# Third layer's position bias in blocks of 64 keys, with routing, sums, tables and step sizes moved

## What was changed

- **Layer 3's bias matmuls.** The table `near16` holds the high part on partitions 0 to 63 and the low part on 64 to 127, for 64 keys; its stationary operand `twice` is two 64-column identities on top of each other, so one matmul adds both parts. Each 128-key block is done as two halves that write PSUM partitions 0 to 63 and 64 to 127. The bias is taken relative to distance 0, so only keys at a distance need the extra rows.
- **Tables.** The matmul over `onehot`, its copy (now with the value at distance 0 subtracted) and the store stand at the end of layer 2's expert pass; SP waits for them before it issues the `y1` loads. `near16` is filled by two ACT copies before the third dense projection's eviction, its low half by two POOL operations; the far rows by DVE at the head of the layer.
- **Routing.** `TC` and `TN` move into DVE's spreading loop of layer 2, the exponentials to ACT's end of that loop, `CT`, the sums and the counts one sequence earlier. `WB` of sequence b moves from sequence b+1 to behind `S2.4` of b, `WH` of b+1 to behind `S2.6` of b, and `low_weights` ahead of POOL's other work.
- **Sums.** DVE adds the two expert outputs; PE only transposes.
- **Step sizes** of tiles 32 to 63: from DVE to POOL, at tiles 12 to 18.

```diff
@@ steps
-        EXTRA = {(-1, "S1", 7): [("TC", 0)], (0, "S2", 3): [("TN", 0)], (0, "S2", 4): [("CT", 0)], (0, "S2", 5): [("EX", 0), ("EX", 1)],
-                 (2, "S1", 2): [("RC", 0)], (2, "S1", 6): [("TE", 0)],
-                 (1, "S2", 5): [("XT", 0)], (2, "S2", 5): [("XT", 1)]}
+        EXTRA = {(-1, "S1", 7): [("CT", 0)], (0, "S2", 5): [("XT", 0)], (1, "S1", 4): [("RC", 0)], (1, "S2", 5): [("XT", 1)],
+                 (2, "S1", 4): [("TE", 0)]}
-                        if (kind, i) == ("O", 0) and b >= 1:
-                            steps.append(("WB", b - 1, b))
-                        if (kind, i) == ("S2", 2) and 0 <= b < BATCH:
-                            steps.append(("WH", b, b))
+                        if (kind, i) == ("S2", 4) and 0 <= b < BATCH:
+                            steps.append(("WB", b, b))
+                        if (kind, i) == ("S2", 6) and 0 <= b < BATCH - 1:
+                            steps.append(("WH", b + 1, b))
@@ attn_pe, S2 of layer 3
-                                n = BAND if kb == 0 else P
                                 for j in range(2):
-                                    a = (2 * j + kb) * SEQ + kb * P
-                                    for part in range(2):
-                                        mm = pe.matmul(out_[:, a:a + n], ident16[:, :], band16[:, part, g * HH + 2 * pr + j, 0:n],
-                                                       start=False, stop=(part == 1))
+                                    for half in range(2):
+                                        at = P * kb + P // 2 * half
+                                        a, n = (2 * j + kb) * SEQ + at, min(P, SEQ - at)
+                                        mm = pe.matmul(out_[half * P // 2:(half + 1) * P // 2, a:a + n], twice,
+                                                       near16[:, g * HH + 2 * pr + j, 0:n], start=False, stop=True)
@@ attn_act, layer 3, before high(2)
+                act.wait_ge(tabs_in, 32)
+                for i in range(2):
+                    heads = slice(i * HEADS // 2, (i + 1) * HEADS // 2)
+                    act.activation(near16[:, heads, :], near32[:, heads, ::-1], ACT.Copy).then_inc(rows_ready, 1)
@@ attn_dve, layer 2, spreading loop
+                if l == 1:
+                    if c < 2:
+                        route1_choose(dve, c + 1)
+                    elif c == 2:
+                        route1_near(dve)
@@ attn_pool, layer 2, round of b
+                    if 0 <= b < BATCH:
+                        low_weights(pool, b)
                     if b == -1:
                         route1_both(pool)
+                        route1_sums(pool)
+                    elif b == 0:
+                        route1_totals(pool)
                     elif b == 1:
-                        route1_sums(pool)
                         route1_place(pool)
-                    elif 2 <= b < BATCH:
+                    elif b < BATCH:
                         route1_dispatch(pool, b - 2)
-                    if 0 <= b < BATCH:
-                        low_weights(pool, b)
@@ moe_pe / moe_dve
-                pe.wait_ge(*MOE.at("y_in%d" % c, 32))
+                pe.wait_ge(*MOE.at("y_sum", c + 1))
                 for t in range(4):
-                    for k in range(2):
-                        mm = pe.matmul(ps[:, c, t * P:(t + 1) * P], y1[k][:, 4 * c + t, :], ident, start=(k == 0), stop=(k == 1))
+                    mm = pe.transpose(ps[:, c, t * P:(t + 1) * P], y1[0][:, 4 * c + t, :], ident)
+            for c in range(NCH):
+                dve.wait_ge(*MOE.at("y_in%d" % c, 32))
+                a_, b_ = (y1[k][:, 4 * c:4 * c + 4, :] for k in range(2))
+                dve.tensor_tensor(a_, a_, b_, ALU.add).then_inc(MOE["y_sum"], 1)
@@ l3_dve, and l3_pool after tile i
-                if i in (10, 12):
-                    step_sizes(i // 2 - 3)
+                if i in (12, 16):
+                    pool.tensor_tensor(quarter(dt3, q), quarter(dt3, q), quarter(sp3, q), ALU.add).then_inc(M["pool_step"], 1)
+                elif i in (14, 18):
+                    pool.tensor_tensor(quarter(du, q), quarter(dt3, q), quarter(uc, q), ALU.mult).then_inc(M["du"], 1)
```

More of the change, by code:

```diff
@@ L751, in attn_act @@
             act.wait_ge(*A.at("bq_done", 1))
-            if l == 2:
-                act.wait_ge(rows_ps, 1)
-                act.activation(rows_sb, pair(2)[0:HEADS, :], ACT.Copy, scale=8.0).then_inc(rows_ready, 1)
             def high(n):
@@ L836, in attn_dve @@
             dve.wait_ge(*A.at("bq_done", 2))
+            step = lambda ins: dve_step(dve, ins)
+            step(dve.memset(neg_max, 0.0))
+            if l == 2:
+                dve.wait_ge(rows_out, 32)
+                step(dve.tensor_copy(b_far[:, 0, :], bias_q[:, :, WIN - 1]))
+                step(dve.tensor_scalar(b_far[:, 1, :], bias_q[:, :, WIN - 1], WC("far_rows"), None, ALU.mult))
+                step(dve.tensor_copy(b_hi16[:, :, :], b_far[:, :, :]))
+                step(dve.tensor_tensor(b_far[:, :, :], b_far[:, :, :], b_hi16[:, :, :], ALU.subtract))
+                rows = neg_max[:, 1, :, :].rearrange("p g (h r) -> p g h r", r=STRIP)
+                for k in range(2):
+                    step(dve.tensor_copy(rows[:, :, :, 1 + 2 * k], b_hi16[:, k, :].rearrange("p (g h) -> p g h", g=G4)))
+                    ins = dve.tensor_copy(rows[:, :, :, 2 + 2 * k], b_far[:, k, :].rearrange("p (g h) -> p g h", g=G4))
+                    step(ins) if k == 0 else ins.then_inc(band_ready, 1)
             def low(n):
@@ L960, in attn_pool @@
             assert made[0] == ALL_ZEROED
+            if l == 2:
+                pool.tensor_tensor(twice, ident16[:, 0:P // 2], ident16[:, P // 2:], ALU.add).then_inc(A["v_zeroed"], 1)
+                pool.wait_ge(*A.at("v_zeroed", ALL_ZEROED + 1))
+                for i in range(2):
+                    heads = slice(i * HEADS // 2, (i + 1) * HEADS // 2)
+                    low = near16[P // 2:, heads, :]
+                    pool.wait_ge(rows_ready, 2 + i)
+                    pool.tensor_tensor(low, near32[P // 2:, heads, ::-1], low, ALU.subtract).then_inc(A["v_zeroed"], 1)
+                pool.wait_ge(*A.at("v_zeroed", ALL_ZEROED + 3))
             pool.wait_ge(*A.at("v_done", 4))
@@ L1226, in route1_place @@
                 step(ins) if d < 32 else ins.then_inc(MOE["m_in"], 1)
-            step(pool.tensor_tensor(first1, end, tiles1, ALU.subtract))
+        def route1_place(pool):
+            step = route1_step(pool)
+            run, total, before_ = runs1[1], counts_of(1), counts_of(0)
+            step(pool.tensor_tensor(first1, ends_of(3), tiles1, ALU.subtract))
             step(pool.tensor_scalar(first1, first1, float(P), None, ALU.mult))
@@ L1358, in moe_act @@
                     act.activation(e1_sb[n % 4], ps[:, 7, 0:P], ACT.Copy).then_inc(MOE["eo"], 1)
+            act.wait_ge(rows_ps, 1)
+            act.activation(base_row[0:HEADS, :], pair(2)[0:HEADS, 0:1], ACT.Copy, scale=-8.0).then_inc(base_done, 1)
+            act.wait_ge(base_done, 1)
+            act.activation(rows_sb, pair(2)[0:HEADS, :], ACT.Identity, scale=8.0, bias=base_row[0:HEADS, :]).then_inc(rows_ready, 1)
             for c in range(NCH):
```

161 lines of the change are left out of this document (75 added, 86 removed).

## The program it belongs to

```python
xn = _layernorm(x)
s = attn(xn); g = silu(ffn(xn)); x = x + s * g
# layer 1: gated linear recurrence; dense fp8 ffn
# layer 2: attention, 16 heads of 8 channels, binarized weights;
#          ffn: top-2 of 8 experts, softmax over near-maximal scores
# layer 3: attention, 16 heads, with a bias by distance:
position_bias = rel_bias[bucket(mem - ctx)]     # 32 buckets, constant from distance 64 on
scores = q @ k.T / sqrt(8) + 8.0 * position_bias
#          ffn: 3 x 128 hidden, integer weights
# layer 4: selective scan, 16 states x 256 channels; ffn: top-2 of 8 experts with capacity
```

## Where the time went without the edit

| | us |
|---|---|
| median of 3 runs (lowest to highest) | 991.57 (990.63 to 996.0) |
| the profiled execution | 993.26 |
| its span, first to last instruction | 991.5 |
| PE busy / DVE / ACT / POOL in the span | 784.5 / 703.8 / 480.4 / 368.9 |
| mean granted TensorE clock | 0.892 |

### Profiler output for the unedited kernel

One profiled execution on the slowest core, in us unless ns is written; L12 is line 12 of the kernel. 1 busy time (PEld: TensorE's weight loads), 2 busy tenths in 40 slices (PEclk: granted clock), 3 DMA queues, 4 the chain that ended last, 5 costly groups with the idle time before them and its releaser, 6 DMA issues.

```text
span 991.5 us, 13685 instructions
## 1 busy us (share of the span) xinstructions
PE 784.5 (79%) x4872; PEld 400.4 (40%) x4872; DVE 703.8 (71%) x1361; ACT 480.4 (48%) x699; POOL 368.9 (37%) x368
## 2 busy tenths in 40 slices
PE   5883795867988996857999998987464678788787
PEld 2331451323435765423555554453121344444344
DVE  2989478656755662586777751268589889889997
ACT  4465352645784443442555563255533245454463
POOL 0000201447662552020000000001797868888860
PEclk9997795777898997885999998978779889999999
DMA  9300000000024113510000000022346525445351
GB/s 364 162 1 0 4 0 1 2 6 29 29 69 134 38 34 91 182 43 1 2 1 2 2 3 1 0 85 69 101 158 189 169 70 205 147 170 177 132 173 43
DMA packets 44339, 76.56 MB, mean 77 GB/s; under 512 B 8479, under 2 KB 30472, under 8 KB 43248
## 3 DMA queue, kind: packets, MB, share of 16 engines
q1 hardware_dynamic: 39952, 67.96, 20.9%
q0 software_dynamic: 4320, 7.72, 2.3%
HBM read 59.83 MB, written 17.01 MB: 78 GB/s over the span
## 4 chain that ended last, share of the span: by engine, by line
PE 45%; DVE 21%; issue 15%; ACT 11%; POOL 5%; DMA 1%; DVEq 0%; SPq 0%; POOLq 0%; ACTq 0%
DVE band L1955 5%; PE ps L743 5%; PE ps L731 4%; DVE arena L1948 4%; PE ps L723 3%; PE ps L290 3%; PE ps L712 2%; ACT arena L804 2%; DVE ttr_out L930 2%; ACT ps L1829 2%; PE ps L610 2%; POOL exp_in L1988 2%; PE ps L704 2%; PE ps L1299 1%; PE ps L649 1%
## 5 line engine op out<-in xcount | busy, mean ns | idle before, releaser
L1948 DVE TENSOR_TENSOR_SCAN arena<-ps,arena 128x1024 f32<-128x1024 f32 x64 | 146.6, 2290 | 27.9 <-ACT ps L1829 13.9
L804 ACT ACTIVATE arena<-ps 128x1024 f32<-128x1024 f32 x128 | 128.3, 1025 | 71.3 <-PE ps L731 54.2
L1829 ACT ACTIVATE ps<-arena,negA 128x1024 f32<-128x1024 f32 x64 | 71.6, 1118 | 131.5 <-DVE arena L1948 131.5
L1692 PE MATMUL ps<-band,w 128*128 128x512 f32 x256 | 123.3, 606 | 0.0
L930 DVE CUSTOM_DVE_ANT_0 ttr_out<-ps,wf 128x256 bf16<-128x256 f32 x256 | 93.1, 420 | 28.3 <-issue 18.0
L1614 PE MATMUL ps<-xq,sel 128*128 128x512 bf16 x128 | 41.2, 405 | 76.7 <-DVE band L1955 67.9
L917 DVE TENSOR_REDUCE arena<-ps 128x4 f32<-128x1024 f32 x64 | 77.1, 1223 | 34.1 <-PE ps L712 33.0
L2029 POOL TENSOR_TENSOR arena<-arena 128x1024 f32<-128x1024 f32 x32 | 76.3, 2387 | 12.5 <-DVE arena L1948 12.1
L712 PE MATMUL ps<-arena 32*128 32x256 f16 x512 | 53.5, 304 | 34.6 <-ACT arena L804 13.3
L1955 DVE TENSOR_TENSOR band<-arena,ps 128x1024 f32<-128x1024 f32 x64 | 76.6, 1197 | 3.5 <-PE ps L1614 3.5
L2029 POOL TENSOR_TENSOR arena<-arena,gate 128x1024 f32<-128x1024 f32 x32 | 75.0, 2361 | 9.9 <-DVE arena L1948 7.7
(11 more groups left out here) (366 smaller groups left out, 1622.3 us busy)
## 6 DMA issues: line engine op xcount, KB each, us to landing
gate<-b_dram SPq DMA_DIRECT2D x32, 512.0 KB, 4.6
arena<-b_dram SPq DMA_DIRECT2D x32, 512.0 KB, 4.1
wf<-pack1f_dram SPq DMA_DIRECT2D x1, 3076.0 KB, 15.2
wf<-bias_rows SPq DMA_DIRECT2D x1, 3072.0 KB, 10.4
exp_in<-band SPq DMA_DIRECT2D x2, 1032.0 KB, 18.9
exp_out<-band SPq DMA_DIRECT2D x2, 1024.0 KB, 20.8
e_in<-band SPq DMA_DIRECT2D x2, 1024.0 KB, 25.5
arena<-e_out SPq DMA_DIRECT2D x8, 256.0 KB, 4.8
```

The lines of the kernel that those rows point to most:

```text
L804: act.activation(probs[g % 2][:, 2 * pr:2 * pr + 2, :, :].rearrange("p h k n -> p (h k n)"), PAIRS[l][("S2", i, b)], ACT.Exp).then_inc(A[" ...
L1692: mm = pe.matmul(ps[:, j, :], ident, hc[i % 2][:, j * CH:(j + 1) * CH], start=False, stop=True, skip_group_check=True)
L1829: act.activation(dA_ps, dt3[:, cb, hf * HALF:(hf + 1) * HALF], ACT.Exp, scale=negA[:, cb * STATE + n:cb * STATE + n + 1]).then_inc(M["dA"], 1)
L1948: dve.tensor_tensor_scan(hst[i % 2], dA_ps, dbu[i % 4], 0.0, ALU.mult, ALU.add).then_inc(M["scan"], 1)
```

## On the chip

Change in run time: -3.6%.

The changed kernel takes 957.99 us (median of 4 runs, 953.31 to 959.25), the kernel before 992.83 in the same series: a ratio of 0.9638 (95% interval 0.9594 to 0.9682). The forecast was 935, with a range from 918 to 957, and the median lies 1 us above that range. The way was right, but of the 58 us forecast only about 35 came. The profiled execution of the changed kernel took 957.49 us, its span is 955.4.

A forecast was written before the change was run, and what follows sets the result against it. Bounds by stretch: layer 2's attention no full engine, with ACT waiting for POOL; a serial chain before layer 3; PE in layer 3; DVE in layer 4. -18 - 12 - 20 - 8 = -58 on 993.26 gave 935, range 918 to 957.

The forecast's parts named there:

- C: Layer 3's bias matmuls: halves run side by side, a unit falls from 1.19 to 0.86 us; -20 us.
- A: Layer 2's routing: POOL's weight work done in time, both long sequences take the length of the third; -18 us.
- B: Sums, tables and lead-in of layer 3: -3.5 sums, -2.0 bias matmul, -7.2 far rows, +1.0 ACT copies; -12 us.
- rival 1: Layer 3: the halves of the bias matmuls run one after the other, gain only 11 us, time 944; chance 0.12.
- rival 4: Layer 3: the bias matmuls' weight loads are laid open, unit 1.62 us, time 982.5; chance 0.04.
- rival 5: Layer 3: PE's clock drops, costing 15.5 us per sequence at the lower level; 1012 with five; chance 0.04.
- D: Layer 4's step sizes moved to POOL: the scan at tile 15 can start 9.4 us earlier; -8 us.
- Rival 3: Layer 4: POOL becomes the bound, tiles 15 to 20 wait for `dbu`, no gain there, time 943; chance 0.08.
- rival 2: Layer 2: POOL stays late, the routing change gains only about 3 us, time 950; chance 0.10.

The follow-up runs named there:

- e2: Changed kernel with POOL making the low weights one round earlier, behind its indirect stores: 948.2 us, ratio 0.9534 to the kernel before.
- e8: e2 plus six useless fp32 matmuls of 512 columns on PE while it waits for the expert outputs: 947.97 us.
- e10: Changed kernel with the two expert outputs added by PE again while it transposes, in place of by DVE: 952.0 us.
- e3: Changed kernel with every bias matmul using the 128-column identity, writing all partitions; leaves out a part of the bias: 956.44 us.
- e4: Changed kernel with layer 3's bias matmuls in their old form on the new table, all else as changed: 968.08 us.
- e1: The changed kernel run again with no edit: 958.12 us (949.63 to 960.9).
- e5: e2 plus useless matmuls in PE's idle time at the head of layer 3's attention: 940.15 to 961.0 us.
- e9: Changed kernel with the step sizes of tiles 32 to 63 of layer 4 back on DVE: 966.4 us.
- e6: e2 with every bias matmul writing all 128 partitions through 64 zero columns, halves in turn, whole bias added: 949.83 us.
- e7: e2 with the even units' bias matmuls in turn over all 128 partitions, the odd units' side by side: 949.34 us.
- e11: e2 with the bias matmuls of two of eight units in turn over all 128 partitions, the others side by side: 947.64 us.
- e12: e2, e10 and e11 in one kernel: 946.59 us, ratio 0.9517 to the kernel before.

## Looking back

### Why the prediction was right in its way and short by 23 us

Of some 22 us missing in the profiled execution, 14.6 are C's and 8.8 A's; the other lines nearly cancel.

**A (-18, came -9.2).** The mechanism was right as far as POOL's lateness goes: the weights were in time, ACT has no wait for POOL at `L818`. The loop grew by 4.5 (5.4 forecast) and the lead-in shrank by 3.05 (4.05). The step that failed is "I expect them done in time and both long sequences to take the length of the third": their new place puts the three POOL operations beside DVE's cast and subtraction, and 14.28 became 15.28 to 16.2. e2 moved them away, and 104.23 us for the seven intervals came near the 102 that the forecast amounts to. The other part is the clock in layer 2, which the forecast left as it was: the second sequence took 17.96 at 0.81, still 17.16 at 0.80 in e2, but 14.59 at 1.00 in e8, whose seven intervals are 99.83. It differs from execution to execution, and why is open. The 3.02 of two 16-column copies was in the earlier trace rows, "beside a POOL operation" was in the prediction, and it was not asked what else would stand there.

**B (-12, came -10.8).** Right in sum by luck, not in its parts. The sums were forecast at -3.5 and gave +0.4 (27.06 to 27.48 from the last expert matmul to the last chunk's norm): DVE's four adds stand ahead of its residual operations, so the first chunk waits for the last load (the four adds start over 6.2 us, where 4 were estimated for the loads), and PE, idle for 7 us, does the norm's first matmuls at the lower clock. e10 shows that nothing is lost without them. The `onehot` matmul gave 2.5 (2.0 forecast): from the last chunk's norm to the first projection matmul 1.65 in place of 4.18. The far rows gave 6.6 of the 7.2: from the end of the spreading loop to the first reduction 0.77 in place of 7.32. Between the two, projections and loop took 26.8 in place of 28.9, although two ACT copies (1.0 charged) stand there now: the first projection matmuls ran at the full clock, 1.95 in place of 3.78, and not at the lower one that the forecast feared.

**C (-20, came -5.4).** The unit and the sequence were sized right. e3 shows that the halves run side by side (rival 1 is out), and the unit of 0.87, where rival 4 needed 1.62, that the weight loads are hidden (a load of the new form takes 0.108 us, of e3's 0.097). What failed is the reason given against rival 5, that PE "would still be busy 97% of the time": it was, and the clock fell. Rival 5 came in part, for one sequence (7 to 8 us) and the whole first one (21.92 at 0.52, before 21.42 at 0.70, where 4 us less were forecast). Undoing C alone costs 10 us (e4).

**The clock in layer 3.** Of all profiles, seven have the bias matmuls side by side in all units (the changed kernel, e1, e2, e5, e8, e9, e10): each has one low stretch between the second and the last copy, which costs 4.2 to 8.1 us. (Without e5, whose traced execution was so long, they are six.) Seven have them over all partitions in some or all units (before, e3, e4, e6, e7, e11, e12): none has one. So it is shown for the traced executions that the form of these matmuls decides it; e3 differs from the changed kernel in nothing else. Which property of them does, and why the stretch comes once and not always in the same sequence, stays open. One rival was not tested alone: side by side PE waits some 0.19 us in most sequences for a reduction (busy 16.30 of 16.50), in e7, e11 and e12 0.05, in the others not at all. And the form need not bring the stretch every time: executions without a trace, as that of e1 at a mean clock of 0.903 and four of e10 at 0.902 to 0.906 (0.889 in the traced one), may have had none.

**D (-8, came -8.9).** Tile 15 came 20.6 us after tile 10 (17.7 to 21 forecast), the second wait of DVE is 1.36 (1.5 forecast), and e9 puts the price of undoing it at 8.3. Here the mechanism was right, and the number too. Rival 3 did not occur; nor did rival 2, POOL being late in layer 2.

### What to carry to other kernels

Before moving work to GpSimd, or along its queue, list what VectorE will do beside it: here casts, copies and operations with two SBUF inputs lasted there, with one exception, until the other's instruction was over; reductions from PSUM did not (1.22 us in both kernels). Where the bound is PE, a leaner matmul gains its columns only at the same clock: read the granted clock of each sequence after the change, and try to make a part of the matmuls wide again before giving up; here that kept the clock, but no median shows a gain of time. Work that is taken off an engine that waits can gain nothing, as the sums here, if what follows it on that engine then begins at the lower clock.

### What was not expected of the hardware

The clock fell to the lower level with PE busy at 1.00 in the windows behind 525 us, amid instructions that had run at the upper level in four sequences before. Two of eight units with wider matmuls, 0.14 us a sequence, were enough to prevent it in the traces of e11 and e12. And a DVE cast of 0.23 us took 0.92 beside POOL's weight work, but beside POOL's issue of an indirect store 0.23 to 0.62, by when it began. In the changed kernel:

```profile
276.60 0.46 DVE L895 CAST arena<-arena 128x128 f16<-128x128 f32 x1
...
276.03 0.97 POOL L1262 DMA_INDIRECT e_in<-arena,band  x1 [0.30 <-issue]
```

It began 0.57 behind the issue and ended 0.06 behind its end; two others (0.62 long and 0.42 behind in the kernel before, 0.47 long and 0.56 behind in e2) ended 0.07 and 0.06 behind it. Casts that began 0.14 to 0.37 behind it, as the one at 247.33 above, took 0.23.
